# A state-space layer with a feed-forward on 8 cores: new slots and opening, and a new end

## The chip, the cores and the metric

The kernel runs on the 8 NeuronCores of one Trainium2 chip. Every core runs the same program on its own data and none sends anything to another. The metric is the device time of the slowest core in microseconds (us). A core has TensorE (PE, with its weight loads PEld), VectorE (DVE), ScalarE (ACT), GpSimd (POOL) and the DMA queues, which SyncE (SP) issues here.

## The reference

Input `x` is (2, 512, 512). The reference computes

```
h    = x * rsqrt(mean(x*x) + eps) * norm_w
proj = h @ in_proj_w.T                  # gate 8192 | hidden 8192, B 1024, C 1024 | dt 128
hBC  = silu(causal_conv(proj[8192:], 4 taps) + conv_b)
dt   = softplus(dt + dt_bias);  A = -exp(A_log)
y    = scan(hidden*dt, A*dt, B, C) + Dp*hidden      # 128 heads of 64, 8 groups of B and C
y    = y * silu(gate); y *= rsqrt(mean(y*y over a group of 1024) + eps); y *= gnorm_w
x1   = layernorm(2*x + y @ out_proj_w.T)
out  = layernorm(x1 + x1 @ W + bias + LoRA(x1) + shared LoRA(x1))
```

## The kernel before, in words

Each core makes 128 of the 1024 output rows, and for them it projects up to 512 tokens (its own 128, `OWN`, and three chunks before, `PRE`). The 8 groups (`NG`) are run one after another. A group has 10 tiles of 128 channels (`NT`): t = 0 is B, t = 1 is C, t = 2 to 9 are the eight hidden tiles. Tile n = 10 g + t has its slot in the stream of each engine, and the order inside a slot is written out by hand; this order and the semaphores set everything that follows.

In slot n TensorE transposes tile n-2 (`turn_hidden`), forms the product of past chunks for tile n-3 (`form_past`, needs `hin`, signal `hev`), makes a gate tile (`gate_tile`), projects tile n (`project`, 12 matmuls in a split of fp32 into two fp32r parts, `split3`), and in some slots multiplies the previous group's `y` by the output weights (`project_out`, four a group, two tiles each) or forms the own-chunk product of half a group (`form_own`). ScalarE casts the high part of the weights (`split_tile`, `split_out`), takes the projection out of its bank with the last tap (`conv_last`), applies SiLU (`conv_silu`), and in slots 7 and 8 makes the decays of the next group (`magnitude`, `decay`: Abs and Exp, with a table load, and one back to SiLU). VectorE adds the other three taps (`conv_rest`), turns the transposed tile into `hin` (`take_hidden`), and builds `y` for each half group: `take_own`, `take_past`, `add_parts`, `apply_gate`. Then `y` is split into `ygh` (`y_hi`, ScalarE) and `ygl` (`y_lo`, VectorE), and its squares are summed (`squares`, `reduce_squares`, `sum_squares`, `take_sum`, `norm_factor`) into one factor for a row, with which `add_out` adds the group's output into `acc`. GpSimd makes the low parts of the weights (`tile_lo`, `out_lo`), `skip_part` and the difference of the decays.

In the opening VectorE makes softplus by a polynomial in 9 steps (L926) and the running sums. TensorE makes the LoRA weights, two products of 1024-row factors (`lora_factor`) and four small ones (`lora_product`), which VectorE adds into `weff` (`take_product`). The end, after group 7 (`LAST`), has the last half group, the normalisation of rows (`stats`), the transpose of `acc`, the product with `weff` (L602) and the second normalisation.

## Time and profile before

| what | value |
| --- | --- |
| time, median of 3 runs | 511.16 us (511.16 to 512.38) |
| the profiled execution | 511.37 us |
| its slowest core | core 5, span 509.5 us (cores 504.2 to 509.5) |
| PE busy | 464.2 us, 91% of the span |
| PEld, DVE, ACT, POOL busy | 76%, 68%, 54%, 53% |
| mean granted clock of core 5 | 0.955 |
| HBM | 143 GB/s over the span |

A share is an average over the whole span. The opening (to about 100 us), the six periods of one group (to about 426 us) and the end differ, and each is to be read in its own rows. A wait in a row is idle time of that engine just before the instruction, and behind the arrow stands who ended it. A granted clock of 1.00 is 2.4 GHz, 0.50 is 1.2 GHz.

### The profile page before, as it was taken

Reading aid. Unit: us, or ns where it says so; the run is one execution under the profiler, and the core shown is the slowest. Engines: PE = TensorE matmul, PEld = TensorE weight load, DVE = VectorE, ACT = ScalarE, POOL = GpSimd, SP = SyncE. Lnnn points to the kernel's source line nnn. Section 1 sums busy time; section 2 is a strip of 40 time slices with the busy share of each in tenths; the row PEclk is TensorE's granted clock in tenths of the full one; section 3 lists DMA queues with packets and bytes.
Section 4 is the critical chain, followed back from the end, with each engine's and each line's share of the span. In section 5 each row is a group of like instructions: output and inputs, shape, how many; then the busy total and the mean of one; then the engine's idle time right before and its main releaser. Section 6 shows DMA issues by size and latency. Waiting matters only on the chain.

```text
span 509.5 us, 7693 instructions; the slowest of 8 cores (504.2 to 509.5 us)
## 1 busy us (share of the span) xinstructions
PE 464.2 (91%) x2711; PEld 385.7 (76%) x2711; DVE 344.7 (68%) x538; ACT 273.6 (54%) x445; POOL 272.4 (53%) x234
## 2 busy tenths in 40 slices
PE   7847799799989999899989998999989998999674
PEld 3636667578878888788878887888878887888541
DVE  2493666678495877686686849586767767786543
ACT  4525544754764558365746486456737483643410
POOL 5503434367535882578355854587247825654701
PEclk9797999999998999899989999999989998999879
DMA  7409981177324954497517832474328532551000
GB/s 221 142 12 239 278 337 44 56 214 226 125 85 119 253 124 124 118 217 204 125 46 227 224 131 78 158 219 138 126 104 219 196 125 61 156 185 54 1 22 21
DMA packets 39093, 73.27 MB, mean 144 GB/s; under 512 B 4144, under 2 KB 12736, under 8 KB 38672
## 3 DMA queue, kind: packets, MB, share of 16 engines
q1 hardware_dynamic: 38640, 72.18, 49.0%
q10 hardware_dynamic: 288, 0.52, 0.4%
q8 instruction: 22, 0.36, 0.3%
q0 software_dynamic: 128, 0.09, 0.2%
q14 instruction: 15, 0.12, 0.1%
HBM read 72.38 MB, written 0.39 MB: 143 GB/s over the span
## 4 chain that ended last, share of the span: by engine, by line
PE 52%; DVE 26%; ACT 12%; issue 7%; DMA 1%; POOL 1%; DVEq 0%; POOLq 0%; ACTq 0%
DVE conv L793 14%; PE bank L364 10%; PE bank L365 10%; PE bank L366 10%; PE bank L434 8%; PE bank L448 4%; ACT conv L635 3%; DVE ygl L863 3%; DVE hin L808 3%; PE bank L461 3%; ACT dec L670 3%; ACT dec L666 3%; PE bank L421 2%; PE bank L412 2%; PE bank L500 1%
## 5 line engine op out<-in xcount | busy, mean ns | idle before, releaser
L793 DVE SCALAR_TENSOR_TENSOR conv<-bank,ctab,conv 128x511 f32<-128x511 f32 (+3 forms) x240 | 169.9, 708 | 125.1 <-ACT conv L635 119.3
L1056 POOL TENSOR_TENSOR wcl<-rawc,wch 128x512 fp32r<-128x512 f32 x77 | 99.0, 1287 | 92.7 <-ACT wch L615 92.7
L364 PE MATMUL bank<-hTh,wch 128*128 128x512 f32 x292 | 123.8, 424 | 3.6 <-DVE conv L793 1.9
L365 PE MATMUL bank<-hTl,wch 128*128 128x512 f32 x292 | 116.9, 401 | 0.0
L366 PE MATMUL bank<-hTh,wcl 128*128 128x512 f32 x292 | 116.5, 399 | 0.0
L1070 POOL TENSOR_SCALAR dT<-conv,ctab 128x128 f32<-128x128 f32 x64 | 61.1, 955 | 87.1 <-ACT conv L648 87.1
L635 ACT ACTIVATE conv<-bank,ctab 128x512 f32<-128x512 f32 x80 | 59.4, 743 | 82.0 <-PE bank L366 81.8
L648 ACT ACTIVATE conv<-conv 128x512 f32<-128x512 f32 x64 | 40.5, 632 | 87.6 <-DVE conv L793 87.6
L1062 POOL TENSOR_TENSOR wol<-rawo,woh 128x1024 fp32r<-128x1024 f32 x30 | 71.2, 2374 | 24.9 <-ACT woh L621 24.9
L434 PE MATMUL bank<-hTo,wgt 128*128 128x128 f32 x512 | 73.3, 290 | 0.0
L434 PEld LDWEIGHTS bank<-hTo,wgt 128*128 128x128 f32 x512 | 66.2, 203 | 3.6 <-issue 3.5
L364 PEld LDWEIGHTS bank<-hTh,wch 128*128 128x128 f32 x292 | 56.5, 194 | 14.4 <-DVE conv L793 2.1
L366 PEld LDWEIGHTS bank<-hTh,wcl 128*128 128x128 f32 x292 | 56.0, 192 | 13.7
L448 PE MATMUL bank<-cbT,hin 128*128 128x128 f32 x384 | 54.7, 279 | 12.7 <-DVE hin L808 12.7
L365 PEld LDWEIGHTS bank<-hTl,wch 128*128 128x128 f32 x292 | 56.3, 193 | 10.2
L448 PEld LDWEIGHTS bank<-cbT,hin 128*128 128x128 f32 x384 | 48.1, 192 | 14.1 <-DVE hin L808 13.4
L615 ACT CAST wch<-rawc 128x512 fp32r<-128x512 f32 x77 | 46.8, 609 | 0.7 <-DMA rawc<-w_tiles 0.7
L808 DVE TENSOR_TENSOR hin<-bank,tmq 128x512 f32<-128x512 f32 x64 | 43.5, 681 | 3.6 <-PE bank L421 3.6
L421 PEld LDWEIGHTS bank<-id_sb,conv 128*128 128x128 f32 x256 | 31.9, 141 | 12.0 <-issue 4.2
L421 PE MATMUL bank<-id_sb,conv 128*128 128x128 f32 x256 | 38.7, 274 | 1.0 <-DVE cbm L816 1.0
L621 ACT CAST woh<-rawo 128x1024 fp32r<-128x1024 f32 x30 | 31.1, 1038 | 0.0
L1078 POOL TENSOR_TENSOR dec<-dec,tmq 128x512 f32<-128x512 f32 x28 | 29.3, 1059 | 0.0
(112 smaller groups left out, 523.5 us busy)
## 6 DMA issues: line engine op xcount, KB each, us to landing
rawc<-w_tiles SPq DMA_DIRECT2D x73, 256.0 KB, 4.4
wgt<-w_gate SPq DMA_DIRECT2D x64, 256.0 KB, 3.3
rawo<-w_out SPq DMA_DIRECT2D x30, 512.0 KB, 4.7
dec<-cs_scr SPq DMA_DIRECT2D x16, 512.0 KB, 6.5
ecsb<-ecs_scr SPq DMA_DIRECT2D x16, 256.0 KB, 6.8
wcc<-w_c SPq DMA_DIRECT2D x8, 256.0 KB, 7.5
lab<-lora_a SPq DMA_DIRECT2D x1, 1024.0 KB, 11.0
lab<-lora_b SPq DMA_DIRECT2D x1, 1024.0 KB, 14.3
```

What stands on the lines that cost most here:

```text
L364: nc.tensor.matmul(out_, wh, xh, start=first, stop=False)
L365: nc.tensor.matmul(out_, wh, xl, start=False, stop=False)
L366: return nc.tensor.matmul(out_, wl, xh, start=False, stop=last)
L421: ins = nc.tensor.transpose(o[:, c * P:(c + 1) * P], conv[:, n % NCV, c * P:(c + 1) * P], id_sb[:, :])
L434: ins = nc.tensor.matmul(gbank[:, q * P:(q + 1) * P], wgt[:, k % NGW, kd, :], hTo[:, kd, HIST:], start=(kd == 0), stop=(kd == KD - 1))
L448: ins = nc.tensor.matmul(past[:, q * P:(q + 1) * P], src[:, c * P:(c + 1) * P], cbT[:, c * P:(c + 1) * P], start=(c == 0), stop=(c == PRE ...
L635: nc.scalar.activation(conv[:, n % NCV, 0:n_out], bank[(n + 1) % 2][:, skip:skip + n_out], ACT.Identity, scale=tab(g, w + TAPS - 1), bias= ...
L793: V.scalar_tensor_tensor(out=o, in0=i, scalar=tab(g, w + TAPS - 1 - s), in1=o, op0=ALU.mult, op1=ALU.add).then_inc(done, 1)
L808: V.tensor_tensor(hin[:, k % NIN, :].rearrange("p (c h n) -> p c h n", c=NC, h=2), bank[2 + i % 2][:, :].rearrange("p (c h n) -> p c h n", ...
L1056: G.tensor_tensor(wcl[:, i % NW].rearrange("p k n -> p (k n)"), rawc[:, i % NRAW, :], wch[:, i % NW].rearrange("p k n -> p (k n)").bitcast ...
L1062: G.tensor_tensor(wol[:, q % 2, :], rawo[:, q % 2, :], woh[:, q % 2, :].bitcast(F32), ALU.subtract).then_inc(wo_lo, 1)
L1070: G.tensor_scalar(dT[:, k % CT, :], conv[:, n % NCV, OWN:], tab(k // CT, CD + k % CT), None, ALU.mult).then_inc(skp, 1)
```

## The change

In the opening, TensorE projects tile 1 at once, then makes the four gate tiles, then tiles 2 to 5 and `cross(0)`, with `lora_factor(0)` between projections 4 and 5 and `lora_factor(1)` before slot 6, where the loop now begins. The LoRA weights are loaded before the running sums are waited for, and `pe_` has its place in `sq`. The `lora_product`s stand in slots 7 to 10, not 9 to 12.

In a period, `add_parts` and `apply_gate` stand in the slot of `take_own` (8 and 2), `y_lo` in slots 9 and 4, `y_hi` and `squares` in slots 9 and 3. The fourth `project_out` of a group goes from slot 9 to slot 1 of the group after (not in the last group), its cast `split_out` and `out_lo` from slot 7 to 9.

At the end, `y_hi` and `y_lo` signal each tile, and `project_out` waits for its own tile (it may also do one tile of its two). The last half group's squares are not reduced by VectorE: `sum_last` sums them on TensorE, four products with a column of ones besides the one of the other half. The transpose takes `acc` as it is, without subtracting the mean: the product with `weff` is of unnormalised rows, and the mean is taken out after it, with the column sums of `weff` (`sum_columns`, a product with a matrix of ones into all rows) times `nmr` = -mean * rs. The four products on zeros ahead of the transpose are gone.

```diff
             load_gate(3)
             load_tile(5)
             load_tile(6)
+            sp.dma_start(la, lora_a).then_inc(s_la, 16)
+            load_tile(7)
+            sp.dma_start(lb, lora_b).then_inc(s_lb, 16)
+            sp.dma_start(ra[RANK:2 * RANK, :], lora_as).then_inc(s_lsh, 16)
+            sp.dma_start(rb[RANK:2 * RANK, :], lora_bs).then_inc(s_lsh, 16)
+            for k in range(CT // 2, CT - 1):
+                load_gate(k)
...
-                    if t in (6, 8):
-                        load_out(g * NPAIR + (t - 6) // 2)
+                    if t == 6:
+                        load_out(g * NPAIR)
+                    if t == 0 and g > 0:
+                        load_out((g - 1) * NPAIR + 1)
+                    if n == NTILES - 2:
+                        load_out(LAST * NPAIR + 1)
...
+                for i in tiles:
                     j = 2 * p + i
+                    pe.wait_ge(ylo, g * CT + j + 1)
                     wh, wl = woh[:, q % 2, i * D:(i + 1) * D], wol[:, q % 2, i * D:(i + 1) * D]
                     if q >= NRING:
...
             def sum_squares(g, where):
                 pe.wait_ge(red, 2 * (g + 1))
...
+                pe.wait_ge(red, 2 * NG - 1)
+                pe.wait_ge(sqd, 2 * NG)
+                parts = [sqs[:, LAST % 2 * 2, :]] + [sq[:, HALF + q * P:HALF + (q + 1) * P] for q in range(CT // 2)]
+                for i, part in enumerate(parts):
+                    ins = nc.tensor.matmul(where, part, onec[:, :], start=(i == 0), stop=(i == len(parts) - 1))
+                ins.then_inc(nrm, 1)
+            def sum_columns():
+                pe.wait_ge(s_weffs, KD)
+                pe.wait_ge(s_onec, 1)
+                pe.wait_ge(hev, NHID)
+                for k in range(KD):
+                    ins = nc.tensor.matmul(bank[2][:, :], onesm[:, :], weff[:, k, :],
+                                           start=(k == 0), stop=(k == KD - 1))
+                ins.then_inc(s_col, 1)
             def lora_factor(i):
...
+            project(1)
+            for k in range(CT // 2):
+                gate_tile(k)
+            project(2)
+            cross(0)
+            project(3)
+            project(4)
+            lora_factor(0)
+            project(5)
+            turn_decays()
+            turn_inputs()
+            turn_hidden(0)
+            gate_tile(4)
+            turn_hidden(1)
+            gate_tile(5)
+            lora_factor(1)
...
                         gate_tile(g * CT + t - 2)
-                    if g == 0 and t in (5, 6, 7, 8):
-                        gate_tile(t - 1)
-                    if n > 0:
-                        project(n)
-                    if g > 0 and t in (3, 5, 7, 9):
+                    if n in (6, 7):
+                        gate_tile(n)
+                    if n in (7, 8, 9, 10):
+                        lora_product(n - 7)
+                    project(n)
+                    if g > 0 and t in (3, 5, 7):
                         project_out((g - 1) * NPAIR + (t - 3) // 2)
-                    if n in (6, 7):
-                        lora_factor(n - 6)
-                    if n in (9, 10, 11, 12):
-                        lora_product(n - 9)
+                    if g > 1 and t == 1:
+                        project_out((g - 1) * NPAIR - 1)
+                    if n == NTILES - 1:
+                        project_out(LAST * NPAIR - 1)
...
+            form_own(2 * LAST + 1, 0, CT // 2 - 1)
+            form_past(NHID - 1)
+            form_own(2 * LAST + 1, CT // 2 - 1, CT // 2)
             pe.wait_ge(sgd, 2 * NG)
             sum_squares(LAST - 1, gbank[:, 0:1]).then_inc(nrm, 1)
-            form_past(NHID - 1)
-            form_own(2 * LAST + 1)
+            sum_columns()
             project_out(LAST * NPAIR + 1)
             project_out(LAST * NPAIR + 2)
-            project_out(LAST * NPAIR + 3)
+            project_out(LAST * NPAIR + 3, (0,))
             pe.wait_ge(nev, LAST)
-            sum_squares(LAST, gbank[:, 0:1]).then_inc(nrm, 1)
-            for _ in range(4):
-                zero_product(bank[2])
-            pe.wait_ge(s_weffs, KD)
-            pe.wait_ge(s_x1, 1)
+            sum_last(gbank[:, 0:1])
+            project_out(LAST * NPAIR + 3, (1,))
+            pe.wait_ge(accs, NG)
             for k in range(KD):
...
-                    ins = nc.scalar.activation(ygh[:, j, :], yv[:, j * P:(j + 1) * P], ACT.Copy,
-                                               scale=tab(g, CW + j))
-                ins.then_inc(yhi, 1)
+                    nc.scalar.activation(ygh[:, j, :], yv[:, j * P:(j + 1) * P], ACT.Copy,
+                                         scale=tab(g, CW + j)).then_inc(yhi, 1)
...
+                        y_hi(2 * g)
+                        squares(2 * g)
+                    if g > 0 and t == 3:
+                        y_hi(2 * g - 1)
+                        squares(2 * g - 1)
+                    if n + 2 < NTILES + 1:
...
+                    if g > 0 and t in (1, 3, 5):
                         split_out((g - 1) * NPAIR + t // 2)
-                    if n == 3:
-                        gate_silu(0)
+                    if g > 0 and t == (7 if g == LAST else 9):
+                        split_out(g * NPAIR - 1)
...
+            act.wait_ge(s_col, 1)
+            nc.scalar.copy(colsum, bank[2][:, :]).then_inc(s_colc, 1)
             act.wait_ge(s_x1T, 1)
             nc.scalar.copy(x1T.rearrange("p k t -> p (k t)"), bank[4][:, :]).then_inc(s_x1c, 1)
...
+                    dve.wait_ge(yhi, g * CT + j + 1)
                     ins = V.scalar_tensor_tensor(out=ygl[:, j, :], in0=yv[:, j * P:(j + 1) * P],
                                                  scalar=tab(g, CW + j), in1=ygh[:, j, :].bitcast(F32),
                                                  op0=ALU.mult, op1=ALU.subtract)
-                ins.then_inc(ylo, 1)
+                    ins.then_inc(ylo, 1)
...
                         take_own(2 * g - 1)
                         take_past(2 * g - 1)
-                    if t == 2 and g > 1:
-                        add_out(g - 2)
-                    if t == 3 and g > 0:
+                        if g > 1:
+                            add_out(g - 2)
                         add_parts(2 * g - 1)
                         apply_gate(2 * g - 1)
-                    if g > 0 and t == 0:
-                        y_lo(2 * (g - 1))
+                    if t == 9:
+                        y_lo(2 * g)
+                    if g > 0 and t == 4:
+                        y_lo(2 * g - 1)
+                    if g > 0 and t == 3:
+                        reduce_squares(2 * (g - 1))
                     if g > 0 and t == 5:
-                        y_lo(2 * g - 1)
-                    if g > 0 and t == 1:
-                        reduce_squares(2 * (g - 1))
...
-            reduce_squares(2 * LAST + 1)
             take_sum(LAST, gbank[:, 0:1])
...
             dve.wait_ge(accs, NG)
             stats()
             dve.wait_ge(s_g, 1)
+            dve.wait_ge(s_x1T, 1)
             V.tensor_scalar(acc[:, :], acc[:, :], mv[:, 0:1], None, ALU.subtract).then_inc(s_x1, 1)
             dve.wait_ge(s_dev, 2)
+            V.tensor_scalar(nmr[:, :], mv[:, 0:1], rs[:, 0:1], -1.0, ALU.mult, ALU.mult).then_inc(s_nmr, 1)
             dve.wait_ge(s_bias, 16)
             dve.wait_ge(s_x1, 1)
-            dve.wait_ge(s_x1T, 1)
             V.scalar_tensor_tensor(out=acc[:, :], in0=acc[:, :], scalar=rs[:, 0:1], in1=biasb,
                                    op0=ALU.mult, op1=ALU.add).then_inc(s_r2, 1)
             dve.wait_ge(s_r2, 1)
+            dve.wait_ge(s_nmr, 1)
+            dve.wait_ge(s_colc, 1)
+            V.scalar_tensor_tensor(out=acc[:, :], in0=colsum, scalar=nmr[:, 0:1], in1=acc[:, :],
+                                   op0=ALU.mult, op1=ALU.add).then_inc(s_r2, 1)
+            dve.wait_ge(s_r2, 2)
             dve.wait_ge(s_ffn, 1)
             V.scalar_tensor_tensor(out=acc[:, :], in0=bank[5][:, :], scalar=rs[:, 0:1], in1=acc[:, :],
                                    op0=ALU.mult, op1=ALU.add).then_inc(s_r2, 1)
-            dve.wait_ge(s_r2, 2)
+            dve.wait_ge(s_r2, 3)
             stats()
             dve.wait_ge(s_dev, 4)
```

The order of instructions shows three places. First ScalarE, from the last magnitude of group 2's slot 8 on (`dec` is the decays, `conv` a tile, `bank` a PSUM bank, `gy` the gate or `y`, `woh` and `wch` casts of weights). Before:

```order
L666 ACTIVATE dec<-dec 128x1024
L670 ACT_TABLE_LOAD
L670 ACTIVATE dec<-dec 128x1024 x2
L635 ACTIVATE conv<-bank,ctab 128x512
L648 ACT_TABLE_LOAD
L648 ACTIVATE conv<-conv 128x512
L658 ACTIVATE gy<-bank 128x512
L635 ACTIVATE conv<-bank,ctab 128x512
L684 ACTIVATE ygh<-gy,ctab 128x128 x4
L675 ACTIVATE sq<-gy 128x512
L615 CAST wch<-rawc 128x512
L648 ACTIVATE conv<-conv 128x512
```

The same place in the changed kernel:

```order
L706 ACTIVATE dec<-dec 128x1024
L710 ACT_TABLE_LOAD
L710 ACTIVATE dec<-dec 128x1024 x2
L675 ACTIVATE conv<-bank,ctab 128x512
L724 ACTIVATE ygh<-gy,ctab 128x128 x4
L715 ACTIVATE sq<-gy 128x512
L688 ACT_TABLE_LOAD
L688 ACTIVATE conv<-conv 128x512
L661 CAST woh<-rawo 128x1024
L698 ACTIVATE gy<-bank 128x512
L675 ACTIVATE conv<-bank,ctab 128x512
```

`ygh` (`y_hi`) and `sq` moved ahead of the SiLU of tile 8 and of the take of tile 9, and a cast `woh` came in between.

Second VectorE, from the end of slot 7's taps in the same group (`hin` is `take_hidden`, `zz` `take_own`). Before:

```order
L808 TENSOR_TENSOR hin<-bank,tmq 128x512
L836 TENSOR_TENSOR zz<-bank,dT 128x512
L845 TENSOR_TENSOR gy<-bank,ecsb 128x512
L793 SCALAR_TENSOR_TENSOR conv<-bank,ctab,conv 128x511
L793 SCALAR_TENSOR_TENSOR conv<-bank,ctab,conv 128x510
L793 SCALAR_TENSOR_TENSOR conv<-bank,ctab,conv 128x509
L808 TENSOR_TENSOR hin<-bank,tmq 128x512
L851 TENSOR_TENSOR gy<-gy,zz 128x512
L856 TENSOR_TENSOR gy<-gy 128x512
```

In the changed kernel:

```order
L864 TENSOR_TENSOR hin<-bank,tmq 128x512
L892 TENSOR_TENSOR zz<-bank,dT 128x512
L901 TENSOR_TENSOR gy<-bank,ecsb 128x512
L907 TENSOR_TENSOR gy<-gy,zz 128x512
L912 TENSOR_TENSOR gy<-gy 128x512
L849 SCALAR_TENSOR_TENSOR conv<-bank,ctab,conv 128x511
L849 SCALAR_TENSOR_TENSOR conv<-bank,ctab,conv 128x510
L849 SCALAR_TENSOR_TENSOR conv<-bank,ctab,conv 128x509
L864 TENSOR_TENSOR hin<-bank,tmq 128x512
L919 SCALAR_TENSOR_TENSOR ygl<-gy,ctab,ygh 128x128 x4
```

The sum and the gate (L851, L856) moved ahead of slot 8's taps, and `y_lo` (`ygl`) follows the next `hin`.

Third TensorE at the end, without its `project_out`s (`...`). Before:

```order
L491 MATMUL bank<-onec,sqs 128x1 x2
L448 MATMUL bank<-cbT,hin 128x128 x3
L461 MATMUL bank<-dec,hin 64x128 x8
...
L491 MATMUL bank<-onec,sqs 128x1 x2
L526 MATMUL bank<-zero 128x512 x4
L597 MATMUL bank<-id_sb,acc 128x128 x4
L602 MATMUL bank<-weff,conv 128x512 x4
```

In the changed kernel:

```order
L472 MATMUL bank<-dec,hin 64x128 x6
L459 MATMUL bank<-cbT,hin 128x128 x3
L472 MATMUL bank<-dec,hin 64x128 x2
L504 MATMUL bank<-onec,sqs 128x1 x2
L523 MATMUL bank<-weff,onesm 128x512 x4
...
L514 MATMUL bank<-onec,sqs 128x1
L514 MATMUL bank<-onec,sq 128x1 x4
...
L637 MATMUL bank<-id_sb,acc 128x128 x4
L642 MATMUL bank<-weff,conv 128x512 x4
```

`form_own` is cut in two around the last `form_past`, the column sums stand ahead of three `project_out`s, and the products on zeros are gone.

## Rows read from the trace of the kernel before

**Rows 1.** TensorE's waits, 0 to 98 us: us in total, times, longest.
```profile
PE bank L412 <- ACT cT L648: 7.1, 1, 7.1
PE bank L448 <- DVE hin L808: 2.7, 1, 2.7
PE bank L509 <- DVE weff L888: 2.7, 2, 1.6
PE bank L364 <- DVE conv L793: 1.9, 1, 1.9
```
**Rows 2.** TensorE's waits, 142 to 430 us.
```profile
PE bank L448 <- DVE hin L808: 10.0, 6, 1.7
```
**Rows 3.** TensorE in order of time, one period: start, us, what.
```profile
206.59 0.94 PE L448 MATMUL bank<-cbT,hin 128*128 128x128 f32 x6 [1.69 <-DVE hin L808]
...
239.74 0.40 PE L364 MATMUL bank<-woh,ygh 128*128 128x512 f32 x1
...
241.13 0.60 PE L421 MATMUL bank<-id_sb,conv 128*128 128x128 f32 x4
...
257.26 0.60 PE L421 MATMUL bank<-id_sb,conv 128*128 128x128 f32 x4
...
261.42 0.82 PE L448 MATMUL bank<-cbT,hin 128*128 128x128 f32 x5 [1.64 <-DVE hin L808]
```
**Rows 4.** Busy us of each engine by stretch, then PEclk, DMA share, GB/s.
```profile
207.00:212.00 5.00, 5.00 (x34) 4.33 (x33) 3.56 (x8) 1.71 (x4) 4.14 (x3) 0.66 0.12 41
40.00:45.00 5.00, 5.00 (x18) 4.35 (x19) 0.00 (x0) 1.91 (x4) 2.85 (x3) 0.59 1.01 227
56.00:60.00 4.00, 1.29 (x12) 1.26 (x12) 3.21 (x5) 2.12 (x4) 1.89 (x3) 1.00 1.18 193
```
**Rows 5.** ScalarE in order of time, slots 7 to 9 of that period.
```profile
239.79 1.03 ACT L621 CAST woh<-rawo 128x1024 fp32r<-128x1024 f32 x1
...
245.47 1.28 ACT L670 ACT_TABLE_LOAD   x1
246.77 2.00 ACT L670 ACTIVATE dec<-dec 128x1024 f32<-128x1024 f32 x2
248.68 0.76 ACT L635 ACTIVATE conv<-bank,ctab 128x512 f32<-128x512 f32 x1
...
253.80 1.28 ACT L684 ACTIVATE ygh<-gy,ctab 128x128 fp32r<-128x128 f32 x4 [0.19 <-DVE gy L856]
254.98 0.61 ACT L675 ACTIVATE sq<-gy 128x512 f32<-128x512 f32 x1
```
**Rows 6.** VectorE in order of time, same period.
```profile
249.47 2.32 DVE L793 SCALAR_TENSOR_TENSOR conv<-bank,ctab,conv 128x511 f32<-128x511 f32 x3 [3.84 <-ACT conv L635]
...
256.50 2.03 DVE L863 SCALAR_TENSOR_TENSOR ygl<-gy,ctab,ygh 128x128 fp32r<-128x128 f32 x4
```
**Rows 7.** The polynomial's line on VectorE: ns min/median/max, first and last start.
```profile
L926 DVE SCALAR_TENSOR_TENSOR gy<-gy x9: 681/691/1757, 22.5 to 32.4; 128x512 f32<-128x512 f32 x9
```
**Rows 8.** A LoRA product on TensorE, in order of time.
```profile
63.21 3.60 PE L500 MATMUL bank<-lab,zz 128*128 128x512 f32 x8
```
**Rows 9.** The end, TensorE and VectorE in order of time.
```profile
477.95 0.80 PE L364 MATMUL bank<-woh,ygh 128*128 128x512 f32 x1 [3.98 <-DVE ygl L863]
489.66 0.79 PE L364 MATMUL bank<-wch,ygh 128*128 128x512 f32 x1 [3.80 <-DVE ygl L863]
494.83 0.50 PE L491 MATMUL bank<-onec,sqs 128*128 128x1 f32 x4
499.99 3.70 PE L602 MATMUL bank<-weff,conv 128*128 128x512 f32 x8 [0.68 <-ACT conv L778]
...
484.31 0.69 DVE L836 TENSOR_TENSOR zz<-bank,dT 128x512 f32<-128x512 f32 x1 [1.11 <-PE bank L461]
496.25 0.75 DVE L894 SCALAR_TENSOR_TENSOR acc<-bank,rg,acc 128x512 f32<-128x512 f32 x1 [0.72 <-POOL rg L1089]
503.79 0.75 DVE L1038 SCALAR_TENSOR_TENSOR acc<-bank,rs,acc 128x512 f32<-128x512 f32 x1 [3.59 <-PE bank L602]
```

180 lines of the change are left out of this document (88 added, 92 removed).

## The prediction

> **What bounds the kernel now.** I read the profile in three stretches: the opening up to the second group, six periods of one group each, and the end. First comes the view of TensorE's waits. The reader is to see there that TensorE, busy for 91% of the span, waits in two places only before the end. In the opening it waits 7.1 + 2.7 + 2.7 + 1.9 = 14.4 us, for ScalarE's SiLU of the C tile, for `hin`, for `weff` and for the taps [rows 1]. In the six periods it waits six times for `hin`, 10.0 us in all, 1.67 each [rows 2].
>
> Second, TensorE's own rows of one period. The same `form_past` (slot 2) begins at 206.59 and at 261.42, so a period is 54.83 us [rows 3]. Third, the granted clock: 0.66 in the 5 us that follow such a wait, so (1 - 0.66) x 5 = 1.7 us of TensorE's work are lost, at 1.2 GHz in place of 2.4 [rows 4]. TensorE's own work in a period is then 54.83 - 1.67 - 1.70 = 51.46 us. A wait does not always cost the clock: around the 2.7 us wait of the opening it stays at 1.00 [rows 4].
>
> Fourth, the rows of ScalarE and VectorE show why `hin` is late. ScalarE holds the exponentials (a table load of 1.28 and 2.00 us of Exp) until 248.68, and only then takes the bank of slot 8 [rows 5]. From 249.47 VectorE has taps, `add_parts`, `apply_gate`, taps, `y_lo` (2.03) and taps in one string up to the late `hin` [rows 6]. Last, the end: TensorE waits 3.98 us and 3.80 us for `y_lo`, and from the last `take_own` (484.31) everything is one chain to the end [rows 9].
>
> **The opening.** The work is the same, the order is not: the four gate tiles, the C projection and the cross product come before VectorE's logarithm is done, the LoRA weights are loaded while DMA is idle, and one LoRA product fills TensorE while decays are made. I walked the new order with the durations of the trace. The engines agree with the kernel before up to 24.2. Then TensorE has work without a real wait up to 50 us (gates, projections 2 to 5 at 2.8 each, two LoRA products of 3.43, 3.60 with the drain [rows 8]), because `conv_rest(0)` and `conv_rest(1)` now end at 27.8. ScalarE's first exponentials end near 56, where projection 6 also ends. From there I find these waits: 0.1 before projection 5, 0.95 in slot 9 (the product waits for `weff`, behind `add_parts` and `apply_gate` on VectorE), 2.0 at `form_past(7)` and 2.3 at the cross product of group 1, which waits for ScalarE's magnitudes, table load and Exp of group 1: 5.35 in all. Before, the same stretch has 14.4 of waits and (1 - 0.59) x 5 = 2.05 lost to the clock [rows 1, 4]. Gain: 16.45 - 5.35 = 11.1 us. I take 0.8 off, since the last two waits may cost the clock once (1.7, half of it hidden in the second wait): **-10.3**. The bounds: -14 if the small gaps close as well, -6 if the first decay blocks land late and the new waits double.
>
> One price was weighed. A polynomial step of VectorE takes 691 ns in the median, and one took 1757, while GpSimd's cast ran (23.2 to 24.5) [rows 7]. In the new order a cast (`tile_lo(6)`) falls on the multiply by A and the scans; one such hit makes `conv_rest(3)`, for which projection 5 waits, 1.07 us late: inside the bounds above. The Trainium skill (SBUF — State Buffer, section "SBUF: two separate sides") says that VectorE operations with two SBUF inputs and GpSimd take turns on one port pair, each for the whole instruction. By that rule the full hit is taken and the opening gives 9.2; by the median row it gives 10.3.
>
> The new opening also adds two switches of ScalarE's tables. A row shows 1.28 for the load and 1.30 up to the next instruction (245.47 to 246.77) [rows 5], which TensorE's 26 us of work cover. The Trainium skill (ScalarE: Activation LUTs, section "What ACT_TABLE_LOAD costs") gives about 2.66 us for each, with a drain; that would be 2.7 us more on ScalarE, of which about half would show.
>
> **The period.** Three things move. On VectorE, `add_parts` and `apply_gate` go ahead of the taps of slots 8 and 2, where VectorE was idle (3.84 us before 249.47 [rows 6]); `y_lo` goes from slot 0 to 9. On ScalarE `y_hi` and `squares` go from slots 0 and 4 to 9 and 3, the fourth `woh` cast from slot 7 to 9. On TensorE the fourth `project_out` goes from slot 9 to slot 1 of the next group, in front of the late `form_past`.
>
> The critical chain of the new period, in the times of the trace: projection 7 is done by 239.95 [rows 3], and `conv_last(7)` may take it at once, since the cast of 239.79 (1.03) is gone [rows 5]: +0.81, taps +2.35, SiLU +0.54, magnitude +1.06, table +1.30, Exp +1.91, so `conv_last(8)` begins at 247.92 (before 248.68). Now what is queued behind it: `y_hi` +1.16 (after 0.68), `squares` +0.53, table +1.29, SiLU(8) +0.54 (252.1), `woh` cast +0.94, gate SiLU +0.48, `conv_last(9)` +0.81, taps +2.35, SiLU(9) +0.67: 257.37. Only then can TensorE transpose tile 9. TensorE's work from 239.74 to that transpose is 257.26 - 241.13 = 16.13 (slots 8, 9, 0 with one `project_out` fewer, but the one of slot 7 before it [rows 3]), so it is there at 255.87: it waits 0.25 for SiLU(8) and 1.25 for SiLU(9), 1.50 together. The former wait, for `hin`, is gone: `take_hidden(9)` is done at 261.0, and transpose, `form_past(8)`, C projection, sums and the moved `project_out` (3.8) bring TensorE to 261.2. So the wait is not removed but replaced: 1.67 becomes 1.50. Six periods: **-1.0**, between -5 (`y_hi` hidden better than I see) and +5.
>
> The clock is the larger part. Six slow stretches of 1.7 us are 10.2 us, the sixth at the start of group 7. The new wait is shorter, in two pieces, and lies between large projections. No row shows a 1.25 us wait in that place, so I bound it: 0 if the clock falls each time, 10.2 if never. The nearest rows are the wait of 1.67 (fell each time) and that of 2.7 (did not) [rows 2, 4]. I take one or two falls: **-8.2**. In group 7 no exponentials run, so nothing waits there.
>
> SP: a load of `rawo` now stands in slot 0 and waits for GpSimd's cast of slot 9 (to 255.5). Behind it are weight tiles not needed for four slots; 0.
>
> **The end.** Up to projection 79 it is unchanged (471.3). `y_lo(14)` now ends at 471.5 in place of 477.9, so `project_out(28)` begins when `wol` is cast, at 474.4, not 477.95 [rows 9]. The transpose of the last tile waits for its SiLU, 476.65; then `form_past(62)`, three quarters of `form_own`, `form_past(63)` and the rest end at 479.45, sums 479.8. `take_own` begins at 480.0, before 484.31 [rows 9]: 4.3 earlier. `apply_gate` ends at 482.9. The column sums (four fp32 products like L602, 3.70 [rows 9]) fill TensorE from 479.8 to 483.5, and `project_out(29)` to 484.9, by which time `y_lo`, signalled by tile, has been ready since 483.7: so the column sums cost 1.2. Then `project_out(30)` 1.4, half of 31 0.7, five one-column products 0.85 (two took 0.34 to the next start, 0.50 with the drain [rows 9]) and the last half 0.7: 488.5. The factor is ready at 488.85 and `add_out` starts there, before 496.25: 7.4 earlier. From `add_out` to the last fused add it was 503.79 - 496.25 = 7.54 [rows 9]. Now: add 0.8, transposes 0.6, copy 0.65, product 3.70, 0.05 = 5.8; statistics, factor and the two other adds (3.9) run beside it. The centring, 1.7, is off the path. Sum -9.1; against it one slow stretch of 1.7, since TensorE idles 0.4 + 0.85 near 475 and 1.1 + 0.6 after the last product, and the four products on zeros are gone: **-7.4**, between -9.1 and -4 (two falls and the column sums at half clock).
>
> **Sum**, against the profiled execution's 511.37 (0.2 above the median of 511.16, span 509.5): 511.4 - 10.3 - 1.0 - 8.2 - 7.4 = **484.5 us**.
>
> **The rivals.**
> A. The clock still falls in every period, since SiLU(8) and SiLU(9) stop TensorE twice within 5 us. For it: all six waits of the kernel before did it. Against: 2.7 us did not. Time: 484.5 + 8.2 = 492.7.
> B. The opening gives back its gain at group 1, because decay blocks land late (their load is issued 3 us later than before) and GpSimd's casts hit VectorE: -5 in place of -10.3, 489.8.
> C. ScalarE becomes the bound, and the kernel is slower. `y_hi` waits for `apply_gate`, and behind it stand SiLU(8), the gate SiLU and `conv_last(9)`. `apply_gate` ends at 247.0, 1.6 before it is wanted (248.6). Each microsecond beyond that stops TensorE in seven groups. The kernel is slower when `apply_gate` is later than 1.6 + 26.9/7 = 5.4 us; at 7 us it gives 522. Nothing in the rows delays it so far.
> D. It does nothing: each moved piece only shifts the wait. The end alone speaks against it, since 4.3 + 1.7 us there do not depend on the periods; 511.
>
> **How the numbers follow.** Forecast 0.69, A 0.12, B 0.11, the waits and the clock both much better than thought (475) 0.03, C 0.03, D 0.02. The forecast's own range is 478 to 491. To hold eight in ten with the bounds of clock (-2/+8), opening (-4/+4) and end (-2/+3), which will not all fall on one side, I take 476 to 496. A measurement of this kernel tells about 0.3% from no change; the chances are 0.95 faster, 0.02 same, 0.03 slower.
>
> **What would show it.** In the new profile: the cross product of group 1 near 91 to 93 us (before 104.1); a period near 53.0 to 53.5, with TensorE waiting for ScalarE's SiLU in slots 0 and 1 and no longer for `hin`; mean granted clock near 0.98 in the periods; `add_out` to the last fused add 5.8 us. The prediction is wrong if the wait for `hin` is still there, if the clock falls after each new wait, if the decays reach the first magnitude late, or if the column sums delay `project_out(30)` by over 3 us.

## The result, and the profile after

The changed kernel takes 487.55 us in the median of four executions (485.99 to 490.53), the kernel before beside it 511.69: the ratio is 0.9534, with a 95% interval of 0.9484 to 0.9585. A second set on another chip gives 0.9545 (0.9525 to 0.9566). Predicted was 484.5 in a range of 476 to 496. All times and ratios leave out executions in a slow state, in which the cores of a whole die run longer at a lower clock. The profiled execution is the longest of the four, 490.53, with a span of 488.6 on its slowest core, core 3; before it was 509.5 on core 5. So 20.9 us of span went in it, where the sum had 26.9; by the medians 24.1 went.

The product `cross(g)` stands in slot 3 of each group and gives two marks that both kernels have, that of group 1 and that of group 7. First TensorE's rows of that line in the kernel before, on core 5, then in the kernel after, on cores 3, 3 and 6: ns min/median/max, first and last start.

```profile
L412 PE MATMUL bank<-cT,bT x8: 275/275/377, 104.1 to 105.0; 128*128 128x128 f32 x8
L412 PE MATMUL bank<-cT,bT x8: 271/275/275, 433.2 to 434.0; 128*128 128x128 f32 x8
```
```profile
L423 PE MATMUL bank<-cT,bT x8: 275/275/348, 99.2 to 100.1; 128*128 128x128 f32 x8
L423 PE MATMUL bank<-cT,bT x8: 273/275/275, 419.2 to 420.0; 128*128 128x128 f32 x8
L423 PE MATMUL bank<-cT,bT x8: 275/275/348, 89.0 to 89.9; 128*128 128x128 f32 x8
```

| stretch | before, core 5 | after, core 3 | gain | predicted |
| --- | --- | --- | --- | --- |
| start to cross product of group 1 | 104.1 | 99.2 | 4.9 | 10.3 |
| six periods | 329.1 | 320.0 | 9.1 | 9.2 |
| cross product of group 7 to the end | 76.3 | 69.4 | 6.9 | 7.4 |

The first line is not the same on all cores. Before, the mark of group 1 lies between 100.1 and 105.6 (mean 102.7); after, between 89.0 and 99.2 (mean 92.7). The mean core gained the 10 us of the prediction, the slowest about half of it, and the slowest sets the time. This execution is an extreme one: in the seven other profiled executions with the same opening (in the table of the experiments) the latest mark lies between 94.1 and 96.3, so against core 5 before the opening gained 8 to 10 there. The spans of the execution with 99.2:

```profile
core 3: 488.6 us, clock 0.978
...
core 6: 478.6 us, clock 0.992
```

What did core 3 wait for? Here are waits of its TensorE up to 100 us (us in total, times, longest), and then ScalarE's wait for weight tiles:

```profile
PE bank L375 <- POOL wcl L1114: 2.4, 1, 2.4
PE bank L445 <- DMA wgt<-w_gate: 2.1, 1, 2.1
PE bank L423 <- ACT cT L688: 2.0, 1, 2.0
PE bank L459 <- DVE hin L864: 1.8, 1, 1.8
PE bank L541 <- DVE weff L944: 1.7, 1, 1.7
...
PE bank L375 <- DVE conv L849: 1.1, 1, 1.1
...
ACT wch L655 <- DMA rawc<-w_tiles: 8.1, 4, 6.1
```

The four waits of TensorE in my walk are here in their places: 2.0 at the cross product, 1.8 for `hin`, 1.7 for `weff`, and 1.1 before projection 5 (VectorE's `conv`). The first two rows are new: gate tile 7 and weight tile 8 (through ScalarE's cast and GpSimd's `wcl`) landed late. The windows around it (busy us of PE, PEld, DVE, ACT, POOL, then clock, DMA share, GB/s) show what that cost:

```profile
36.00:40.00 4.00, 3.91 (x11) 1.56 (x9) 3.90 (x9) 3.44 (x7) 1.39 (x2) 1.00 0.11 33
...
56.00:60.00 4.00, 1.91 (x16) 1.68 (x15) 1.16 (x2) 3.97 (x6) 0.64 (x1) 1.00 1.04 397
60.00:64.00 4.00, 4.00 (x11) 2.09 (x11) 3.41 (x5) 1.21 (x2) 1.47 (x2) 0.59 1.03 397
64.00:68.00 4.00, 4.00 (x14) 3.03 (x13) 0.00 (x0) 0.24 (x1) 0.00 (x0) 0.56 0.65 242
```

DMA is nearly idle from 36 to 40 us, when it could have carried them, and full when they are wanted. Behind the waits TensorE runs at 0.59 and 0.56 for 8 us, so another 3.4 us are lost: (1 - 0.575) x 8. This loss is not bound to the late loads: in the second profiled execution core 3 waits 1.4 us for the same gate tile, its clock stays at 1.00 from 56 to 72 us, and its mark is 96.3.

The period, as [rows 2 to 4] show it for before. TensorE's waits from 94 to 440 us, one window of a whole period, and TensorE's and ScalarE's rows of slots 8 to 1:

```profile
PE bank L432 <- ACT conv L688: 8.2, 12, 1.0
...
206.00:260.00 54.00, 52.63 (x335) 45.09 (x334) 39.94 (x63) 32.45 (x53) 31.31 (x26) 1.00 0.53 161
...
245.13 0.63 PE L432 MATMUL bank<-id_sb,conv 128*128 128x128 f32 x4 [0.35 <-ACT conv L688]
...
250.25 0.63 PE L432 MATMUL bank<-id_sb,conv 128*128 128x128 f32 x4 [1.02 <-ACT conv L688]
...
254.12 0.83 PE L459 MATMUL bank<-cbT,hin 128*128 128x128 f32 x6
```
```profile
240.59 0.76 ACT L675 ACTIVATE conv<-bank,ctab 128x512 f32<-128x512 f32 x1
241.25 1.27 ACT L724 ACTIVATE ygh<-gy,ctab 128x128 fp32r<-128x128 f32 x4
242.42 0.62 ACT L715 ACTIVATE sq<-gy 128x512 f32<-128x512 f32 x1
243.06 1.28 ACT L688 ACT_TABLE_LOAD   x1
244.36 0.63 ACT L688 ACTIVATE conv<-conv 128x512 f32<-128x512 f32 x1
...
246.32 0.77 ACT L675 ACTIVATE conv<-bank,ctab 128x512 f32<-128x512 f32 x1
```

A period is (419.2 - 99.2)/6 = 53.33 us. The wait for `hin` is gone (the late `form_past` at 254.12 has none), two waits for a SiLU stand in its place, 0.35 + 1.02 = 1.37, and the granted clock is 1.00 in every period.

In the kernel before, the clock did not fall in every period on every core. Core 5 has six periods of 54.85 us, but on cores 1, 4 and 7 the mean period is 54.33 to 54.35: on each of them it stayed at 1.00 behind two of the six waits for `hin`, 6 of the 48 waits of all cores, and a period behind such a wait takes 53.3. The waits are equally long (1.64 to 1.71 us). Two of core 4, with the 5 us behind each:

```profile
153.31 0.94 PE L448 MATMUL bank<-cbT,hin 128*128 128x128 f32 x6 [1.69 <-DVE hin L808]
206.58 1.59 PE L448 MATMUL bank<-cbT,hin 128*128 128x128 f32 x6 [1.69 <-DVE hin L808]
...
153.50:158.50 5.00, 5.00 (x40) 4.29 (x40) 3.80 (x8) 1.94 (x4) 4.16 (x3) 1.00 0.29 98
207.00:212.00 5.00, 5.00 (x35) 4.26 (x35) 3.49 (x8) 1.70 (x4) 4.14 (x3) 0.69 0.07 26
```

The end, as [rows 9]: TensorE, then VectorE, on core 3.

```profile
463.24 0.83 PE L459 MATMUL bank<-cbT,hin 128*128 128x128 f32 x6
...
466.51 3.68 PE L523 MATMUL bank<-weff,onesm 128*128 128x512 f32 x8
...
476.35 0.66 PE L637 MATMUL bank<-id_sb,acc 128*128 128x128 f32 x4 [0.92 <-DVE acc L950]
477.68 5.12 PE L642 MATMUL bank<-weff,conv 128*128 128x512 f32 x8 [0.68 <-ACT conv L834]
...
466.77 0.69 DVE L892 TENSOR_TENSOR zz<-bank,dT 128x512 f32<-128x512 f32 x1
...
475.54 0.75 DVE L950 SCALAR_TENSOR_TENSOR acc<-bank,rg,acc 128x512 f32<-128x512 f32 x1 [0.72 <-POOL rg L1147]
...
482.90 0.75 DVE L1096 SCALAR_TENSOR_TENSOR acc<-bank,rs,acc 128x512 f32<-128x512 f32 x1 [2.98 <-PE bank L642]
```
```profile
476.00:480.00 4.00, 2.98 (x7) 1.59 (x8) 3.30 (x7) 0.59 (x1) 0.79 (x2) 0.64 0.00 0
```

From the cross product of group 7 the last `take_own` comes after 47.6 us (before 51.1), `add_out` after 56.4 (before 63.1). But `add_out` to the last fused add takes 7.36, as it did before (7.54), because the product with `weff` takes 5.12 us where it took 3.70, at a clock of 0.64. On the cores whose end is longest (cores 2, 4 and 5, 71.0 us) it takes 6.4 to 6.7.

### The profile page after: what moved, and what is told of

Same layout as the page of the kernel before. It is cut to its first block, busy times and chain, and to the rows that moved or that the text cites. A ratio compares the mean times of both kernels' runs of the same rounds, so it can differ in the third digit from the quotient of the medians.

```text
span 488.6 us, 7713 instructions; the slowest of 8 cores (478.6 to 488.6 us)
## 1 busy us (share of the span) xinstructions
PE 457.7 (94%) x2717; PEld 376.2 (77%) x2717; DVE 342.0 (70%) x540; ACT 276.4 (57%) x448; POOL 259.3 (53%) x234
## 4 chain that ended last, share of the span: by engine, by line
PE 62%; ACT 17%; DVE 9%; issue 5%; DMA 5%; POOL 1%; SPq 1%; POOLq 0%; ACTq 0%; DVEq 0%
PE bank L375 12%; PE bank L377 12%; PE bank L376 12%; PE bank L445 9%; DVE conv L849 8%; PE bank L459 5%; ACT conv L675 4%; PE bank L432 4%; DMA wgt<-w_gate 3%; ACT conv L688 2%; DMA rawc<-w_tiles 2%; ACT dec L710 2%; ACT woh L661 2%; PE bank L472 2%; PE bank L423 2%
## 5 line engine op out<-in xcount | busy, mean ns | idle before, releaser
L1128 POOL TENSOR_SCALAR dT<-conv,ctab 128x128 f32<-128x128 f32 x64 | 47.8, 747 | 101.3 <-ACT conv L688 100.9
L688 ACT ACTIVATE conv<-conv 128x512 f32<-128x512 f32 x64 | 40.4, 632 | 92.7 <-DVE conv L849 92.6
L675 ACT ACTIVATE conv<-bank,ctab 128x512 f32<-128x512 f32 x80 | 59.3, 741 | 58.7 <-PE bank L377 58.2
L445 PE MATMUL bank<-hTo,wgt 128*128 128x128 f32 x512 | 68.7, 278 | 2.2 <-DMA wgt<-w_gate 2.1
L377 PEld LDWEIGHTS bank<-hTh,wcl 128*128 128x128 f32 x292 | 56.4, 193 | 13.8
L445 PEld LDWEIGHTS bank<-hTo,wgt 128*128 128x128 f32 x512 | 62.0, 192 | 5.0 <-issue 2.7
L459 PE MATMUL bank<-cbT,hin 128*128 128x128 f32 x384 | 53.3, 275 | 1.8 <-DVE hin L864 1.8
L432 PEld LDWEIGHTS bank<-id_sb,conv 128*128 128x128 f32 x256 | 30.7, 141 | 22.1 <-DVE hin L864 14.8
```

The costliest lines, as they stand in the source:

```text
L377: return nc.tensor.matmul(out_, wl, xh, start=False, stop=last)
L432: ins = nc.tensor.transpose(o[:, c * P:(c + 1) * P], conv[:, n % NCV, c * P:(c + 1) * P], id_sb[:, :])
L445: ins = nc.tensor.matmul(gbank[:, q * P:(q + 1) * P], wgt[:, k % NGW, kd, :], hTo[:, kd, HIST:], start=(kd == 0), stop=(kd == KD - 1))
L459: ins = nc.tensor.matmul(past[:, q * P:(q + 1) * P], src[:, c * P:(c + 1) * P], cbT[:, c * P:(c + 1) * P], start=(c == 0), stop=(c == PRE ...
L675: nc.scalar.activation(conv[:, n % NCV, 0:n_out], bank[(n + 1) % 2][:, skip:skip + n_out], ACT.Identity, scale=tab(g, w + TAPS - 1), bias= ...
L688: nc.scalar.activation(dst, src, ACT.Silu).then_inc(silu, 1)
```

## The experiments

Each ratio is to the kernel before, timed on the same chip; times are medians. The marks are read from the profiled execution of each run, on all eight cores.

| run | ratio, 95% interval | mark of group 1, cores | period | mark of group 7 to the end |
| --- | --- | --- | --- | --- |
| before | 1 | 100.1 to 105.6 | 54.3 to 54.9 | 75.5 to 76.9 |
| after, first | 0.9534, 0.9484 to 0.9585 | 89.0 to 99.2 | 53.33 | 69.4 to 71.0 |
| after, again | 0.9545, 0.9525 to 0.9566 | 89.5 to 96.3 | 53.32 | 69.4 to 71.0 |
| early loads | 0.9490, 0.9473 to 0.9507 | 89.8 to 92.9 | 53.33 | 69.4 to 71.1 |
| warm end | 0.9522, 0.9484 to 0.9561 | 89.4 to 95.0 | 53.32 | 67.9 to 68.0 |
| ScalarE's order | 0.9360, 0.9339 to 0.9381 | 89.8 to 94.4 | 51.85 | 67.5 to 70.5 |
| all three | 0.9256, 0.9239 to 0.9273 | 89.9 to 93.5 | 51.85 | 67.5 to 67.7 |
| old end, rest new | 0.9563, 0.9542 to 0.9584 | 88.7 to 94.4 | 53.32 | 71.6 to 72.5 |
| new end, rest old | 0.9941, 0.9925 to 0.9956 | 101.2 to 106.5 | 54.3 to 54.9 | 71.3 to 74.5 |
| before, wait filled | 0.9885, 0.9860 to 0.9911 | 100.2 to 108.2 | 53.28 | 75.4 to 77.7 |
| old feed-forward | 0.9544, 0.9519 to 0.9570 | 89.7 to 94.7 | 53.33 | 68.8 to 70.4 |
| no column sums | 0.9570, 0.9544 to 0.9596 | 87.9 to 95.4 | 53.32 | 68.7 to 71.9 |
| longer wait | 0.9541, 0.9519 to 0.9562 | 89.6 to 94.1 | 53.85 | 68.0 to 71.1 |

**The changed kernel again.** No edit.

> The changed kernel once more, as the yardstick for the three beside it on one chip: 484 to 491 us. If the spread of the spans over the cores (10 us in its first profile, 5 before) comes from loads that land late on some cores, the first wait of ScalarE for a weight tile and of TensorE for the last gate tile of group 0 differ from core to core again, and the cores with the long waits are those with the long spans. If it were the arithmetic of the new opening that misses its order, all cores would reach the cross product of group 1 equally late.

487.9 us. ScalarE's wait for weight tiles is 3.9 to 7.2 us on the eight cores, TensorE's for gate tile 7 nothing on five of them and 0.9, 1.5 and 1.4 on cores 5, 1 and 3, which are the three with the longest spans (484.1, 485.2, 486.0). That is what late loads would give.

**Early loads.**

```diff
-            for k in range(CT // 2, CT - 1):
+            for k in range(CT // 2, CT):
                 load_gate(k)
+            load_tile(8)
+            load_tile(9)
+            sp.dma_start(weff[:, :, :], ffn_w).then_inc(s_kern, 16)
             sp.wait_ge(s_cs, NC)
...
-                    if n == 4:
-                        sp.dma_start(weff[:, :, :], ffn_w).then_inc(s_kern, 16)
```

> Only the place of four kinds of loads in SyncE's queue is changed: the last gate tile of group 0, weight tiles 8 and 9 and the feed-forward weights are issued ahead of SyncE's wait for the column sums, instead of behind two broadcasts of decay growth. Theory (the opening loses what it lost on the slowest core to loads that are issued late and then share the queues): the 6.1 us wait of ScalarE for weight tile 8 and the 2.1 us wait for gate tile 7 go, the cross product of group 1 comes near 90 us on every core (it was 89.0 to 99.2), the spans lie within 5 us of each other, and the time falls by 4 to 8 us. Rival (the opening is bound by the order of VectorE's and GpSimd's work, loads only shift with it): no change beyond 1 us. Second rival (the early loads take the bandwidth that the first weight tiles need): the first convolutions come later and the time rises by 1 to 4 us.

Confirmed in kind, smaller in size: 485.4 us beside 487.9, 2.8 us by the two ratios, whose intervals do not overlap. The wait for the gate tile is gone on every core, that of ScalarE is 0.6 to 3.4, the marks of group 1 lie within 3.1 us of each other (6.8 beside it), and the latest is 3.4 us earlier. The two windows of core 3 that answer to those above show a full DMA at 36 us and a full clock at 60:

```profile
36.00:40.00 4.00, 4.00 (x13) 2.08 (x11) 3.87 (x9) 2.98 (x6) 2.03 (x2) 1.00 0.95 372
...
60.00:64.00 4.00, 4.00 (x24) 3.29 (x26) 2.80 (x5) 1.69 (x3) 0.84 (x1) 1.00 0.86 276
```

Not all of those 3.4 us show in the time, since here the core with the latest mark also had a long end, 71.0. The other runs with late loads have latest marks of 94.1 to 96.3, so the edit is worth 1.2 to 3.4 us of mark.

**A warm end.**

```diff
+            zero_product(bank[3])
             pe.wait_ge(accs, NG)
...
+            nc.tensor.matmul(bank[3][:, 0:256], zero[:, 0:P], zero[:, 0:256], start=True, stop=True)
             pe.wait_ge(s_x1c, 1)
```

> Extra work alone: one product of a zero tile (512 columns) ahead of TensorE's wait for the last add of y's tiles, and one of 256 columns behind the four transposes, so that TensorE has work in both waits of the end. Theory (the unnormalised rows gained nothing because the clock fell in the feed-forward product, which took 5.1 to 6.7 us instead of 3.7): the product takes 3.7 to 4.2 us, add_out to the last fused add falls from 7.4 on the slowest core to 5.8 to 6.2, and the time falls by 1.2 to 3.0 us. Rival (the product is long for another reason, a late weight tile or the new reads): it stays at 5.1 to 6.7 and the time is unchanged or 0.2 to 0.4 longer.

The product takes 3.70 on the slowest core, `add_out` to the last fused add is 477.30 - 471.36 = 5.94, and all eight cores need 67.9 to 68.0 us for the end instead of 69.4 to 71.0. The time (488.6) does not show it beside the opening's scatter (its interval holds the ratio of the changed kernel); the mechanism is shown by the rows, the gain in time is not shown by this run alone.

```profile
473.50 3.70 PE L645 MATMUL bank<-weff,conv 128*128 128x512 f32 x8 [0.24 <-ACT conv L837]
...
472.00:476.00 4.00, 3.70 (x13) 1.94 (x13) 3.12 (x7) 0.59 (x1) 0.79 (x2) 1.00 0.00 0
```

**ScalarE's order in slot 9.**

```diff
                     if t == 9:
                         y_hi(2 * g)
-                        squares(2 * g)
...
-                    if t == 9:
-                        gate_silu(2 * g + 1)
...
                     conv_last(n)
+                    if t == 9:
+                        squares(2 * g)
+                        if 0 < g < LAST:
+                            split_out(g * NPAIR - 1)
+                        gate_silu(2 * g + 1)
```

> In slot 9 of each group ScalarE's last sum of the convolution (conv_last of tile 9) is moved ahead of the squares, of the split of the output tile and of the gate's SiLU; nothing is added or removed. Theory (what is left of the wait in a period, 1.02 us for the SiLU of tile 9, is ScalarE's order): the wait goes from 1.02 to below 0.2, a period from 53.3 to 52.3 to 52.6, the time falls by 4 to 6 us. Rival (ScalarE is the bound in these slots, so that what is moved back is missing later): the wait comes back at slot 0 or at `y_hi`, the period stays within 0.2 of 53.3 and the time is the same.

478.4 us, 9.5 below the changed kernel and more than expected; six periods of 1.47 us less make 8.8 of it. The period is 51.85 and TensorE has no wait left in it, not the one of 1.02 and not that of 0.35: in a window of 52 us it is busy for 51.94.

```profile
206.00:258.00 52.00, 51.94 (x332) 44.60 (x331) 39.45 (x62) 32.50 (x52) 31.70 (x27) 1.00 0.56 162
```

So TensorE's own work in a period is 51.85 us, and it is now the bound of the period.

**The old end under the new slots, and the new end under the old slots.** The first takes the changed kernel and puts back `y_lo` by group, the old order of the sums, the squares of the last half on VectorE, the centring and the four zero products, and drops the column sums; the second puts only those into the kernel before. The line that divides them in `project_out`, as the first has it:

```diff
-                    pe.wait_ge(ylo, g * CT + j + 1)
+                    pe.wait_ge(ylo, g * CT + (p // 2 + 1) * CT // 2)
```

> The new slots and the new opening with the old end (y signalled by group, the squares summed on VectorE, normalised rows into the feed-forward with two zero products ahead, no column sums). Theory (the parts add up, the end is worth 5.3 to 6.7 us): 493 to 495 us, the cross product of group 1 at 89 to 96 us, periods of 53.32 us, and 75.5 to 77 us from the last cross product to the end. Rival (the end's gain hangs on the new slots' order, ScalarE being nearer its limit there): 496 or more, with more than 77.5 us from the last cross product to the end.

> The kernel before with the new end alone. Theory (parts add up; the clock falls in the feed-forward product with the zero products gone): 505 to 507 us, 69.4 to 71.5 us from the last cross product to the end instead of 75.5 to 76.9. Rival (the end's gain of 7.4 us as predicted, the feed-forward product at full clock): 503.7 or less, and 68 us to the end. Second rival (y by tile gains nothing where the slots are the old ones): 509 or more.

(The first expectation speaks of two zero products; the run has the four of the kernel before.) Both expectations missed, in the same direction: the new end is worth less. The first run takes 489.1 us; by its ratio the old end costs 0.9 us, with intervals that overlap (by the mean stretch from the mark of group 7 to the end, 72.3 beside 70.1, it costs 2.2). The second takes 508.7; the new end alone brings 0.6%, 3 us. What I had booked for the end is mostly the slots': with the old end under the new slots the stretch from the cross product of group 7 is already 72.5 on core 5, against 76.3 before. In it `take_own` comes 47.0 us after the mark (before 51.1), since `y_lo(14)` no longer stands in TensorE's way, and `add_out` 59.3 (before 63.1, with the new end 56.4):

```profile
473.80 0.75 DVE L948 SCALAR_TENSOR_TENSOR acc<-bank,rg,acc 128x512 f32<-128x512 f32 x1 [0.72 <-POOL rg L1139]
```

**Before, with the wait filled.**

```diff
+                    if t == 2 and g > 0:
+                        pe.wait_ge(p1, 2 * g - 1)
+                        zero_product(own)
                     for k in pasts_at(n):
```

> The kernel before with extra work alone: one product of a zero tile of 512 columns in slot 2 of groups 1 to 6, ahead of the state's past product, inside TensorE's wait of 1.67 us for `hin`. It removes none of the wait. Theory (in the periods the larger term is the clock, which fell to half for 3.4 us behind that wait, and not the wait): the granted clock stays at 1.00 in the periods, a period falls from 54.85 to 53.2 to 53.8, the time falls by 6 to 10 us. Rival (the wait itself and the order of the slots are what the new slots gained): the period stays at 54.3 to 54.9 and the time within 1.5 us. Second rival (one product is too little, what is left of the wait still brings the clock down): the clock of the stretches behind the wait stays at 0.6 to 0.8.

(By its `g > 0` the edit stands in groups 1 to 7, not 1 to 6 as the expectation has it.) The period falls from 54.85 on core 5 to 53.28, the same within 0.04 on all eight cores, and the clock is 1.00 in all of them; 1.57 us each, 9.4 in six. It is the same 53.3 that the kernel before has in the few periods in which its clock stays up. Not one of the kernel's own instructions has moved. The window of a period and the wait that is left (of the 1.67), on core 3:

```profile
205.00:258.00 53.00, 52.28 (x330) 44.58 (x329) 39.54 (x61) 32.11 (x52) 33.10 (x26) 1.00 0.63 160
...
PE bank L448 <- DVE hin L811: 4.3, 6, 0.7
```

The time fell by 5.8 us, to 506.0, just under the range expected. The mean core gained 8.6 in the periods, since three cores had lost less to the clock before, and most of the rest went in the opening, which this edit does not aim at: the marks of group 1 are 1.8 us later in the mean than before, the latest at 108.2.

**A longer wait in the changed kernel.**

```diff
                     if t == 9:
                         gate_silu(2 * g + 1)
+                        if 0 < g < LAST:
+                            nc.scalar.copy(spare[:, :], zero[:, :])
```

> Extra work on ScalarE alone: one copy of a zero tile (128x512, about 0.6 us) ahead of the last sum of the convolution in slot 9 of groups 1 to 6, so that TensorE's second wait of the period grows from 1.02 to about 1.6 us, near the 1.67 behind which the clock fell to half in every period of the kernel before. Theory 1 (what kept the clock up in the new periods is that the waits became short): the clock falls behind the longer wait, a period takes 55.0 to 55.7 us and the time rises by 10 to 14 us. Theory 2 (the place counts, large projections before and behind the wait, and not its length): the clock stays at 1.00, a period takes 53.9, and the time rises by 3.6 us.

Theory 2 by the trace, here core 5: the second wait is 1.53, the period 53.85, and the clock stays at 1.00, on all eight cores.

```profile
245.48 0.63 PE L433 MATMUL bank<-id_sb,conv 128*128 128x128 f32 x4 [1.53 <-ACT conv L689]
...
205.00:258.00 53.00, 51.12 (x327) 43.86 (x326) 38.49 (x61) 32.38 (x53) 30.87 (x26) 1.00 0.61 157
```

The 3.2 us that the periods cost do not show in the time (488.4 beside 487.9), and of the 3.6 us that Theory 2 forecast nothing is seen: the slowest core's mark of group 1 was 92.9 here and 96.3 there. The wait is still 0.14 shorter than those of the kernel before, of which 42 in 48 brought the clock down and 6 of the same length did not. So length alone does not decide; whether the place does is not shown.

**The old feed-forward, and no column sums.** The first normalises the rows ahead of the product again, with two zero products, and has no column sums; the second only leaves out the column sums and their add, so the mean is not taken out of its output.

```diff
             sum_squares(LAST - 1, gbank[:, 0:1]).then_inc(nrm, 1)
-            sum_columns()
             project_out(LAST * NPAIR + 1)
```

> The changed kernel with the old feed-forward: normalised rows (the centring ahead of the transposes again), two products on zeros ahead of them as extra work, no column sums; y by tile and the last squares on TensorE stay. Theory (unnormalised rows gained nothing here, since the feed-forward product lost to the clock what they took off the path, and the column sums cost 1.0 to 1.2 on top): the feed-forward product takes 3.1 us from first to last start, the same as in the kernel before, and from the last cross product to the end it is 68.0 to 69.2 us, where the changed kernel has 69.4 to 71.0; the time falls by 0.5 to 2.5 us. Rival (the unnormalised rows are the larger part of the new end): 70.5 to 72.5 and a time 1 to 2 us longer.

> The changed kernel without the column sums of the feed-forward weights and without the add that takes the mean out with them: the output lacks that term. Theory (the column sums stand in a wait of 2.0 us for the first y_lo and cost 1.0 to 1.2 us beyond it): project_out(29) begins 1.0 to 1.2 earlier against the last cross product; from there to the end 68.2 to 69.9. Rival (they fill a wait and cost nothing): the same 69.4 to 71.0.

Neither came as expected. Without the column sums `project_out(29)` begins 3.1 us earlier, but ahead of `project_out(30)` TensorE now waits 2.3 us for `y_lo`, and on 13 of the 16 cores of the two runs it comes out of the wait at half clock: there `add_out` is 57.0 to 57.2 us behind the mark, not 56.4. On the other three cores the clock stays up behind the same wait, and `add_out` is at 55.5 to 55.6. The row and the windows are those of the kernel without column sums, core 5:

```profile
PE bank L375 <- DVE ygl L916: 2.3, 1, 2.3
...
464.00:468.00 4.00, 1.69 (x6) 1.21 (x5) 3.39 (x8) 1.80 (x5) 0.00 (x0) 0.87 0.19 66
468.00:472.00 4.00, 4.00 (x19) 3.22 (x18) 0.19 (x2) 0.00 (x0) 0.25 (x1) 0.70 0.00 0
```

The column sums thus paid for themselves on most cores: they cost 0.8 us (56.4 beside 55.5 to 55.6) and save 0.7 where the clock falls without them. With the old feed-forward seven cores end at 70.3 to 70.4, within the 69.4 to 71.0 of the new one, and its ratio (0.9544) is the same: in the changed kernel unnormalised rows brought nothing that these runs can tell. With the clock up in both they do: 68.8 on the one core of the old feed-forward whose clock stayed up, 67.9 to 68.0 with the warm end.

**All three edits together**: early loads, ScalarE's order and the warm end.

> The changed kernel with all three: the loads ahead of the wait for column sums, ScalarE's last sum of the convolution ahead of squares, split and gate in slot 9, and the two zero products at the end. From the parts' own traces: the cross product of group 1 at 90 to 93 us, six periods of 51.85, 67.5 to 68.0 us from the last cross product to the end, so spans of 469 to 472 and a time of 471 to 475 us. Theory (the three are on different stretches and add up): 473. Rival (the shorter period changes what comes late at the end or brings the clock down elsewhere): 476 to 480, as the new order of ScalarE alone.

473.5 us (ratio 0.9256), 14.8 us below the changed kernel by the two ratios. The parts' marks add up on every core. The clock through the end of core 2:

```profile
460.00:464.00 4.00, 3.70 (x14) 1.71 (x13) 2.97 (x6) 0.59 (x1) 1.15 (x3) 1.00 0.00 0
464.00:468.00 4.00, 2.28 (x6) 0.73 (x4) 2.30 (x5) 0.00 (x0) 0.00 (x0) 1.00 0.00 0
```

## Why the prediction was right, and where it was not

The direction and the size came out, 3.1 us above the number and inside the range. Behind that stand one step that held, one that held on the mean core alone, and two whose sums were near for partly wrong reasons.

**The opening, mis-sized: -10.3 became -4.9 on the core that sets the time of the first execution, outside the bounds of -14 and -6.** The mean over cores (10.0) and the waits that I walked (2.0 for `hin`, 2.3 for the magnitudes, 0.95 for `weff`, 0.1 before projection 5; found 1.8, 2.0, 1.7 and 1.1) show that the new order of work does what was said. The step that failed is "the LoRA weights are loaded while DMA is idle", without asking what is still queued behind it: gate tile 7, tiles 8 and 9 and `weff` stay behind SyncE's wait and two broadcasts, and TensorE now wants them earlier than before. It is a relation of rival B (loads late), but with weight tiles and not decay blocks, and in this execution at B's full price (-5). In the others the latest mark was 94.1 to 96.3, where the sum gives 104.1 - 10.3 = 93.8 (the 91 to 93 among the signs does not follow from it), so there the step was short by 0.3 to 2.5. The run with early loads shows the cause: the waits for these loads shrink or go, and the latest mark falls from 96.3 to 92.9.

One of the two misses among the waits was priced in advance (the other, 1.7 for `weff` in place of 0.95, stays unexplained). The wait before projection 5 is 1.1 us on every core. On core 5 the second of VectorE's four scans, begun at 35.6 while GpSimd's cast ran (35.37 to 36.78), took 1430 ns in place of 408:

```profile
L997 DVE TENSOR_TENSOR_SCAN hin<-cbm,hin x4: 391/408/1430, 35.3 to 37.3; 128x128 f32<-128x128 f32 x4
...
35.37 1.41 POOL L1114 TENSOR_TENSOR wcl<-rawc,wch 128x512 fp32r<-128x512 f32 x1
```

This is the full hit that the prediction priced at 1.07 us and left out of its sum, 1.02 here, and 9.2 in place of 10.3 for the opening would have been the better number. It is what the Trainium skill (SBUF — State Buffer, section "SBUF: two separate sides") gives: a VectorE operation with two SBUF inputs and a GpSimd operation that reads SBUF take turns on one port pair for whole instructions. The trace agrees: the scan ended at about 37.0, just behind the cast.

**The new waits in the period, right**: 0.25 + 1.25 predicted, 0.35 + 1.02 found, in the two places named, with none for `hin`. The -1.0 should have been -1.8 for the waits, (1.67 - 1.37) x 6. But TensorE's own work is 51.85 to 51.95 us in a period, where the kernel before has 53.28 - 1.67 = 51.6 at full clock (51.46 worked out): 0.35 us more in each, 2.1 in six. That the periods gained 9.1 where 9.2 was forecast is luck: -1.8 for the waits, -9.4 for the clock and +2.1 for the work, beside -1.0, -8.2 and nothing. The table load of the chain is 1.28 us, 1.30 to the next instruction (243.06, 244.36), as in [rows 5]; the Trainium skill (ScalarE: Activation LUTs, section "What ACT_TABLE_LOAD costs") gives about 1.28 for the load itself, with which these rows agree, and 2.66 with a drain, which no row of this kernel shows.

**The clock in the periods, in kind right, in size short**: it never fell, where one or two falls were taken. With the old slots and a filled wait the clock alone is worth 1.57 us a period, 9.4 in all, more than the whole 9.1 that the periods gained. The new order of the slots gained what it did because its waits leave the clock up. Taking a wait away was not needed for that.

**The end, near for the wrong reasons: -7.4 became -6.9 on this core, -5.3 to -6.7 on the others.** "`take_own` begins 4.3 earlier" was 3.5 (47.6 beside 51.1). "`add_out` 7.4 earlier" was 6.7. "`add_out` to the last fused add 5.8" was 7.36, and on core 5 8.92: the slow stretch of 1.7 that I took off fell just there and cost 1.4 to 3.0, at 5.12 to 6.7 us for the product; with two zero products put back it took 3.70 on all eight cores. "The column sums cost 1.2" was 0.8 and left out what they keep: without them `add_out` came 0.7 later on most cores.

**The rivals.** A (the clock falls in every period) and D (nothing changes) are out by the window of the period. What spoke for A, that all six waits of the kernel before brought the clock down, was read on core 5 alone; on three other cores two of the six did not. C (ScalarE becomes the bound) was half there: `apply_gate` was never late in the six periods, as forecast, but ScalarE was the bound of the new periods by 1.37 us, and reordering it gave 1.47. Saying that the wait "is not removed but replaced" should have led to the next question, whether the replacement can be taken away as well.

What stays open: the opening was not run apart from the slots, so its share is read from marks; and what decides whether a wait brings the clock down is not settled, since waits equal in place and length did on some cores and not on others.

## What to carry to other kernels

Price a wait with what it does to the clock behind it, and before rebuilding an order to remove one, try to fill it: one zero product a period was worth as much in the periods as the new slots. Read the clock behind a wait on all cores, since one core's trace does not tell how often it falls. Work that fills a wait is not mere waste, to be taken out for nothing; count what it kept up (here the zero products and the column sums of the end). On eight cores an opening that starts work earlier must be read on every core: what was comfortably early in the load queue becomes the last to land on some of them, and these set the time.
